# The operand rows of q and k interleaved by dimension in SBUF instead of stacked in row blocks

### What does this kernel compute?

```python
def reference(x, Wq, Wk, Wv, Wo, ...):
    xn = _layernorm(x)
    x = x + attn(xn, Wq, Wk, Wv, Wo) + ffn(xn, ...)
    return x

def attn(x, Wq, Wk, Wv, Wo):
    q, k, v = ...                      # 16 heads of 16 dimensions
    q = _apply_rope(q)
    k = _apply_rope(k)
    scores = jnp.einsum('bhqd,bhkd->bhqk', q, k) / 4
    scores = jnp.where(causal, scores, -jnp.inf)
    attn = jax.nn.softmax(scores, axis=-1)
    out = jnp.einsum('bhqk,bhkd->bhqd', attn, v)
    return out @ Wo.T

def ffn(xn, ...):
    # 6 of 32 experts for each token, by sigmoid router scores, and one shared expert
    eo = down(silu(gate(xn)) * up(xn))
    return combine(eo) + shared(xn)
```

### What was edited?

Row block i of an operand took the partitions 16i to 16i + 15. It now takes the partitions i, i + 6, i + 12, ..., i + 90, so that dimension d of block i is partition 6d + i. The same slice serves q and k, in the expert block and in attention; the sizes and the order of the loads, their sources and the three rows of the maximum stay as they are, and so do the matmuls, which sum over all 96 partitions (99 with the maximum).

```diff
 def operand_loads(qk_parts, q, k, b, half):
 
     for i, (qpart, kpart) in enumerate(zip(QPART, KPART)):
-        rows = slice(HD * i, HD * (i + 1))
+        rows = slice(i, ROWS, len(QPART))
         for dst, part, chunk in ((q, qpart, half), (k, kpart, KD + half)):
             yield (dst[rows, HEADS // KD * half:HEADS // KD * (half + 1)],
                    qk_parts[part, chunk, b].rearrange("(d h) t -> d h t", d=HD))
```

### What does the profiler show before the change?

The page is one execution under the profiler, slowest core; times in us unless marked ns, Lnnn a source line. Parts: engine busy times, 40 slices in busy tenths (PEclk is TensorE's granted clock), DMA queues, the critical chain, the costliest instruction groups (busy, mean ns, idle before and its releaser), DMA issues. The chain is left out here.

```text
span 790.0 us, 12552 instructions
## 1 busy us (share of the span) xinstructions
PE 654.8 (83%) x3481; PEld 443.0 (56%) x3481; DVE 446.0 (56%) x1331; ACT 267.9 (34%) x597; POOL 333.0 (42%) x418
## 2 busy tenths in 40 slices
PE   5998988852799999999999999999770749559695
PEld 5743555531477777777777777777530325224343
DVE  6599686750377767777777777774202242333432
ACT  2333565640122222222222222222370527427460
POOL 1133799992133333333333333333063636526550
PEclk9999899985799999999999999999995859869796
DMA  6674689879743738382838283234399978943330
GB/s 227 174 143 82 201 235 261 256 227 151 117 108 102 166 97 167 93 171 92 177 92 176 93 175 94 94 85 109 101 127 181 178 170 134 167 113 117 90 111 27
DMA packets 79497, 112.16 MB, mean 142 GB/s; under 512 B 12023, under 2 KB 66263, under 8 KB 76727
## 3 DMA queue, kind: packets, MB, share of 16 engines
q1 hardware_dynamic: 66559, 80.09, 42.6%
q0 software_dynamic: 10704, 29.24, 17.2%
q10 hardware_dynamic: 2176, 2.10, 0.9%
HBM read 79.77 MB, written 31.52 MB: 141 GB/s over the span
## 5 line engine op out<-in xcount | busy, mean ns | idle before, releaser
L897 POOL DMA_INDIRECT xg<-xn_dram,slot_token x127 | 120.3, 947 | 254.1 <-PE bank L909 244.1
L917 PE MATMUL bank<-w_gu,exT 128*128 x508 | 175.6, 468 | 0.0
L933 PE MATMUL bank<-w_dn,ehT 88*128 x508 | 132.0, 382 | 1.3 <-ACT ehT L982 1.1
L1036 DVE CUSTOM_DVE_ANT_0 junk<-bank,mask 128x512 bf16<-128x512 f32 (+3 forms) x256 | 117.5, 483 | 0.0
L933 PEld LDWEIGHTS bank<-w_dn,ehT 88*128 88x128 f32 x508 | 94.5, 191 | 32.3 <-issue 12.3
L917 PEld LDWEIGHTS bank<-w_gu,exT 128*128 128x128 f32 x508 | 93.3, 193 | 30.6 <-issue 1.8
L1173 POOL DMA_INDIRECT gath<-slots_y_dram,cidx x96 | 92.4, 963 | 28.7 <-issue 24.4
L987 ACT ACTIVATE esilu<-bank 128x176 f32<-128x176 f32 x127 | 40.3, 317 | 188.1 <-PE bank L917 188.1
L982 ACT ACTIVATE ehT<-bank 88x256 f32<-88x256 f32 x127 | 48.1, 379 | 112.8 <-PE bank L926 112.7
L1014 DVE TENSOR_TENSOR eh<-bank,esilu 128x176 f32<-128x176 f32 x127 | 43.4, 342 | 67.8 <-ACT esilu L987 67.0
L1335 DVE SCALAR_TENSOR_TENSOR acc<-gath,topw,base 128x256 f32<-128x256 f32 x16 | 8.0, 498 | 127.6 <-DMA gath<-slots_y_dram,cidx 113.3
(11 more groups left out here) (147 smaller groups left out, 889.1 us busy)
## 6 DMA issues: line engine op xcount, KB each, us to landing
slots_y_dram<-ey SPq DMA_DIRECT2D x127, 128.0 KB, 1.7
front<-qk_parts_dram SPq DMA_DIRECT2D x120, 128.0 KB
qk_parts_dram<-front SPq DMA_DIRECT2D x24, 256.0 KB, 2.8
w_dn<-in_down_w_dram SPq DMA_DIRECT2D x4, 1408.0 KB
w_gu<-in_gate_w_dram SPq DMA_DIRECT2D x16, 352.0 KB, 4.0
w_gu<-in_up_w_dram SPq DMA_DIRECT2D x16, 352.0 KB, 4.4
q_second<-qk_parts_dram SPq DMA_DIRECT2D x24, 128.0 KB
k_second<-qk_parts_dram SPq DMA_DIRECT2D x24, 128.0 KB
```

Source lines behind the costliest of these rows:

```text
L897: pool.indirect_dma_start(out=xg[:, j % XB, :], out_offset=None, in_=shared.xn_dram, in_offset=bass.IndirectOffsetOnAxis(ap=slot_token[:, ...
L917: mm = pe.matmul(psGU[b][:, 0:2 * M].rearrange("p (g m) -> p g m", g=2), xT[:, b, k, :], w_gu[:, :, bass.ds(e, 1), k, :].rearrange("p g e ...
L933: mm = pe.matmul(psY[:, 0:D], hT[:, j % 2, k, :], w_dn[:, bass.ds(e, 1), k, :].rearrange("p e n -> p (e n)"), start=(k == 0), stop=(k == 1))
L1036: ins = dve.tensor_tensor_reduce(junk[:, n % 3, i * w:(i + 1) * w], bk[:, i * w:(i + 1) * w], mask[:, SEQ - w:SEQ], 1.0, NEG, ALU.add, ALU ...
```

### How long did it take before?

| what | before |
|---|---|
| median of 3 runs | 793.59 us (788.54 to 796.65) |
| the profiled execution | 791.8 us, its span 790.0 us |
| TensorE matmul busy | 654.8 us, 83% of the span |
| VectorE, ScalarE, GpSimd busy | 446.0, 267.9, 333.0 us |
| moved by DMA | 112.16 MB, mean 142 GB/s |
| load queue of SyncE and ScalarE | 80.09 MB, 42.6% of 16 engines |
| loads of q and k parts in the expert block / in attention | 96 / 72, 128 KB each |
| last chain: DMA of the gathers in attention | 8% of the span |

### What was predicted before the run?

The prediction took transfers to bound the kernel at the start of the expert stage and in attention, with TensorE busy through most of the expert stage. It summed 792 - 19 (attention) - 4 (expert start) = 769 us, range 748 to 788.

### Faster or slower?

The kernel now needs 6.0% less time.

The changed kernel takes 746.61 us (median of 4 runs, 745.53 to 748.17) against 792.91 us for the kernel before it on the same chip: ratio 0.9397, 95% interval 0.9357 to 0.9437. The profiled execution has a span of 744.5 us, 45.5 less than the 790.0 of before. Both move 79,497 packets and 112.16 MB, and each engine has the same instructions; one TensorE record is missing from the second trace (3,480 against 3,481).

A forecast was written before the change was run, and what follows sets the result against it.

The forecast's parts named there:

- the cause it named: Loads of q and k parts: writes into 16 neighbouring partitions crowd a few ways into SBUF, rows six apart spread over most.
- The rival that a load's reads or small packets might be the limit: All q and k loads: their low rate comes from reads or packets, time stays near 793 us; within 1%, chance 0.12.
- The old price: Expert stage, stretches with and without loads: loads ran at about 39/0.34 = 115 GB/s per full share of the transfer engines.
- The term for attention: Attention: of 33 us saved on three batches of loads, 19 reach the path through shorter gather waits.
- The new rate: Attention: a batch of 24 loads (3.1 MB) takes 16 us at an assumed 200 GB/s instead of 27, 11 less.
- the saving: Attention: 11 us less for each of three batches, 33 us, of which 19 were let through to the path.
- The term for the expert start: Start of the expert stage: TensorE's 5.8 us wait for gathered rows behind the first loads shrinks by 4 us.
- The row it stood on: Expert start: TensorE waited 5.8 us in one piece for gathered rows behind the first loads.
- The rival for a slower end: Strided destination spreads worse over transfer engines: a batch takes a quarter longer, about 813 us; slower by over 1%, chance 0.06.

### Why was the prediction wrong?

The prediction said 769 us, range 748 to 788, faster with 0.82. The direction was right, and so was the cause it named, the neighbouring partitions of the destination; two terms of the sum were too small, and 746.6 us fell below the range.

The main cause of the measured gain: with 16 neighbouring partitions as the destination of a load the full transfer engines moved only about 128 GB/s, and the gathers that shared the engines slowed with them. Rows six partitions apart lift that to 268 GB/s (129 GB/s at a share of 1.01, and 201 at 0.75, in the same four microseconds), and a row of 8 KB takes 463 ns in the mean instead of 722. That the destination layout does it is shown: sources, sizes and packets were the same in all layouts, and with the neighbours kept and only the issue slowed a row still took 699 ns.

That the reason is rows crowding on a few ways into SBUF is argued from the layouts in between. They follow the largest number of rows that meet on one way, if a way serves a group of four partitions and the group 32 further, and partitions from 64 on have ways of their own. At the expert start, in the first three of the six row blocks, the median row of 8 KB took 1026 ns with four rows on a way, 681 with three, 579 and 552 with two, and 471 with every sixth partition; the windows there gave 128, 168, 240, 260 and 268 GB/s per full share. The Trainium skill, "SBUF — State Buffer" (Door 1: The DMA port swizzle), gives that map: groups of four partitions, the group 32 further on the same port, the group 64 further on another. The slow start with every third partition agrees with it. The windows hold gathers as well, so these are rates of the mixture, and the proportion is only near 1/4, 1/3, 1/2.

The rival that a load's reads or small packets might be the limit fell: sources and packets were unchanged in all layouts, and the rate went with the destination alone.

Step by step, first what was right. Through most of the expert block loads cost no time: TensorE is busy for all of 300 to 340 us in both kernels, and from the ninth gather of the block to its last the two kernels take the same time within 0.1 us. The old price, 115 GB/s per full share from two windows, is near the 128 of the stretch at the start of the loads.

The term for attention was mis-sized: 19 us forecast, 33.1 measured (221.7 to 188.6 us). Two steps in it were too careful. The new rate was assumed as 200 GB/s with no row behind it, where 268 was measured; three batches of 3.1 MB at 128 and at 268 GB/s then save, as an estimate, 3 x (24.6 - 11.7) = 39 us and not 33. And only 58% of the saving was let through to the path, about 9 us from the first long gather wait and 10 from the next three. On the chains these waits fell from 22.2 to 7.9 us and from 39.2 to 14.8 together. Against the estimate of 39 us, 33.1 arrived, 86%. Other work took over only a little: all gather waits on the chain in attention fell from 66.9 to 25.4 us, 41.5 less, so about 8 us came back elsewhere on it, and the matmuls' share rose from 8% to 10%. The forecast had also counted only the loads, but the gathers became cheaper too, from 136 to 106 us of engine time in the whole kernel with the same packets.

The term for the expert start was mis-sized more: 4 us forecast, 13.9 measured (385.6 to 371.7 us). The row it stood on, one wait of 5.8 us, came from a list that began at 200 us, while TensorE had been starved since 183: over the whole start it waited for gathered rows 21.6 us before and 11.1 after. The clock followed: before, TensorE worked for 9.4 of the 20 us from 188 to 208 us, and its granted clock was 0.50, 1.2 GHz, in most of that stretch; after, it worked without a break from 192 us, and the clock was back at 1.00, 2.4 GHz, from 196 us. How much of the 13.9 us the clock made was not separated. From 188 to 208 us TensorE did 75 matmuls instead of 21. With the expert block's loads alone put back on neighbouring partitions the kernel took 758.0 us, 11.4 more than with all of them spread, and its expert block took 386.5 us, so this term is the expert block's own, and all but 0.1 us of it is there at the block's ninth gather.

The rival for a slower end, that a strided destination spreads worse over the engines, did not happen. A rival that the prediction had not named is a small part at most: a strided load takes longer to issue, and that alone could help. With neighbouring partitions and the loads issued as slowly, the kernel gained 1.1% (0.4 to 1.9%) and not 6%. By what way it gained is open, since its gathers used as much engine time as before (137 against 136 us), and how much of it holds in the changed kernel was not separated.

Open: with every fourth partition the kernel was 4.8 us faster than with every second (747.9 against 752.7), though by the map above both put two rows on a way, and as fast within 0.2% as with every sixth, where most ways hold one and two or three hold two. So the largest number of rows on a way does not give the whole order; which engines meet on a way, or a finer structure within it, may matter, and no run here tells.

### What carries over to other kernels?

A load into few partitions is judged by which partitions they are: here 16 rows next to each other halved the rate of the transfers in flight, and where a sum over partitions lets you number them freely, as here, spreading them costs no more than a slower issue. Look for it where the share of the transfer engines is 1 and GB/s is far below the kernel's best stretch (here 129 to 152 against 261). When such a stretch is priced, list the waits from its very start, and count what the other transfers and the clock get back.

### What did the runs show that was not expected?

Issuing a load became slower. On the SyncE queue a load of 128 KB took 0.42 us to issue with neighbouring partitions and 0.59 us with a stride of 2, 3, 4 or 6 (medians, from the view of line 1123, here of the kernel after):

```profile
L1123 SPq DMA_DIRECT2D q_second<-qk_parts_dram x24: 511/589/1119, 558.2 to 644.2; - x24
```

The packets are the same in number. At 0.59 us a load the queue offers at most 222 GB/s of loads. Issue may therefore be a limit in the first four microseconds (201 GB/s at a share of 0.75), but those hold the start itself too, and in the next four the engines, with the gathers, are at a share of 0.96 and 257 GB/s. Whether more spread would gain anything there was not tested.
